# A vision tower with mixture of experts: gate taken from the residual sum, second norm's power ahead of the scatters, first weight split over two rounds

**Profiler page.** The page is one execution under the profiler, slowest core; times in us unless marked ns, Lnnn a source line. Parts: engine busy times, 40 slices in busy tenths (PEclk is TensorE's granted clock), DMA queues, the critical chain, the costliest instruction groups (busy, mean ns, idle before and its releaser), DMA issues.

```text
span 300.4 us, 6118 instructions
## 1 busy us (share of the span) xinstructions
PE 243.4 (81%) x2272; PEld 221.2 (74%) x2272; DVE 188.9 (63%) x582; ACT 134.3 (45%) x308; POOL 134.3 (45%) x159
## 2 busy tenths in 40 slices
PE   0977897999999999548621199999999999999950
PEld 0766695899898989436411199998989898989940
DVE  4233454468686887555446168888787979797710
ACT  1020544254454587324105055657484848483410
POOL 6000413044445454764033033575757666666164
PEclk9999999799999999955765579999999999999995
DMA  7912293222434252501010654466747383303033
GB/s 201 351 47 78 41 329 91 71 58 89 116 119 147 93 179 73 195 0 38 18 53 19 204 205 151 169 196 159 214 141 220 135 247 111 37 2 37 2 37 37
DMA packets 14758, 35.38 MB, mean 118 GB/s; under 512 B 3397, under 2 KB 7434, under 8 KB 12682
## 3 DMA queue, kind: packets, MB, share of 16 engines
q1 hardware_dynamic: 11402, 30.66, 30.8%
q0 software_dynamic: 3328, 4.34, 8.3%
HBM read 25.00 MB, written 7.90 MB: 109 GB/s over the span
## 4 chain that ended last, share of the span: by engine, by line
PE 48%; DVE 17%; SPq 11%; DMA 8%; POOL 6%; issue 4%; ACT 3%; POOLq 1%; ACTq 0%; DVEq 0%
DVE hid_lo L766 7%; DVE hid_hi L764 6%; PE psum L816 6%; SPq L238 6%; PE psum L992 5%; PE psum L993 5%; PE psum L994 5%; PE psum L837 4%; PE psum L850 3%; PE psum L796 3%; DMA b_sb<-in_b 3%; PE psum L863 3%; PE psum L975 2%; POOL xbuf L372 2%; PE psum L873 2%
## 5 line engine op out<-in xcount | busy, mean ns | idle before, releaser
L334 POOL TENSOR_TENSOR w_lo<-w_sb,w_hi 128x512 fp32r<-128x512 f32 x32 | 41.0, 1284 | 38.4 <-ACT w_hi L414 38.4
L511 ACT ACTIVATE psum<-psum,b_sb 128x270 f32<-128x270 f32 x64 | 29.2, 457 | 43.4 <-PE psum L977 43.4
L390 POOL DMA_INDIRECT out<-yr,back x24 | 36.8, 1535 | 20.3 <-ACT yr L531 10.6
L975 PE MATMUL psum<-x_hi,w_hi 128*128 128x270 f32 x128 | 41.3, 323 | 1.6 <-issue 1.6
L992 PE MATMUL psum<-hid_hi,w_hi 128*128 128x270 f32 x128 | 37.7, 294 | 0.0
L976 PE MATMUL psum<-x_lo,w_hi 128*128 128x270 f32 x128 | 37.3, 292 | 0.0
L977 PE MATMUL psum<-x_hi,w_lo 128*128 128x270 f32 x128 | 37.3, 291 | 0.0
L994 PE MATMUL psum<-hid_hi,w_lo 128*128 128x270 f32 x128 | 36.8, 288 | 0.0
L993 PE MATMUL psum<-hid_lo,w_hi 128*128 128x270 f32 x128 | 36.8, 288 | 0.0
L325 POOL TENSOR_TENSOR rstd<-var,half 128x1 f32<-128x1 f32 x24 | 13.6, 567 | 46.9 <-DVE var L575 23.0
L764 DVE CAST hid_hi<-psum 128x270 fp32r<-128x270 f32 x64 | 27.9, 436 | 7.3 <-ACT psum L511 7.3
(11 more groups left out here) (135 smaller groups left out, 511.9 us busy)
## 6 DMA issues: line engine op xcount, KB each, us to landing
w_sb<-in_w SPq DMA_DIRECT2D x16, 1024.0 KB, 5.2
x_sb<-in_xh SPq DMA_DIRECT2D x8, 384.0 KB, 4.0
xbuf<-empty SPq DMA_DIRECT2D x8, 260.0 KB
xg<-xbuf SPq DMA_DIRECT2D x8, 260.0 KB
kblk<-kT SPq DMA_DIRECT2D x64, 32.0 KB, 2.0
out<-h_sb SPq DMA_DIRECT2D x8, 128.0 KB
wt_sb<-in_wt SPq DMA_DIRECT2D x1, 768.0 KB, 5.5
wk_sb<-in_wk SPq DMA_DIRECT2D x1, 512.0 KB, 7.8
```

The source lines that it names most:

```text
L334: pool.tensor_tensor(w1_lo[:, e % 2, c], w1_sb[:, e % 2, c], w1_hi[:, e % 2, c], ALU.subtract).then_inc(w1_split, 1)
L390: pool.indirect_dma_start(out=out[:, :], out_offset=bass.IndirectOffsetOnAxis(ap=back[0:n, e % 2, t:t + 1], axis=0), in_=yr[0:n, e % 2, t, ...
L511: act.activation(h, h, ACT.Gelu_apprx_tanh, bias=b1_sb[:, e, j:j + 1]).then_inc(h_done, 1)
L975: pe.matmul(h, w1_hi[:, r, k], x_hi[:, r, c, :], start=(c == 0), stop=False)
```

**Timings so far.**

| what | value |
|---|---|
| median time of 3 runs | 302.23 us (301.57 to 304.88) |
| the profiled execution's own time | 302.4 us |
| its span in the profile | 300.4 us |
| TensorE matmul busy | 243.4 us (81%) |
| VectorE busy | 188.9 us (63%) |
| ScalarE busy | 134.3 us (45%) |
| GpSimd busy | 134.3 us (45%) |

**Reference program.**

```python
h = _L0_tok_ref(x, L0_tok_W, L0_tok_b)
h = h + _L0_attn_ref(_layernorm(h), ...)
h = h + _L0_ffn_ref(_layernorm(h), ...)

def _L0_ffn_ref(x, Wg, W1, b1, W2, b2):
    ...
    probs = softmax(xf @ Wg)
    topv, topi = top_k(probs, K)
    gates = topv / sum(topv)
    eidx = topi.reshape(-1)
    oh = one_hot(eidx, e)
    pos = sum(cumsum(oh, axis=0) * oh, axis=-1) - 1
    keep = pos < cap
    dest = where(keep, eidx * cap + pos, e * cap)
    buf = zeros((e * cap + 1, d)).at[dest].set(repeat(xf, K, axis=0))
    expert_in = buf[:e * cap].reshape(e, cap, d)
    h = gelu(einsum('ecd,edh->ech', expert_in, W1) + b1[:, None, :])
    y = einsum('ech,ehd->ecd', h, W2) + b2[:, None, :]
    ...  # rows are gathered back, weighted with gates * keep, and summed
```

**Modification.** Four things change. The gate's logits are taken from the residual sum h itself, with a gate weight whose column mean has been subtracted (wgc), and the factor of the norm is applied as the scale of the exponential; the column sum comes from a matmul with ones at the start. GpSimd's scatters of a group are issued one round later, behind the next group's power of the second norm and ahead of its spreading of the probabilities. The weight of expert 0 is rounded by ScalarE one round earlier (at the end of round 5), and split by GpSimd in two chunks in each of rounds 6 and 7, where four chunks stood in round 7. The routing is written with fewer VectorE operations: the running count starts at the experts' offsets, its addition stands behind the send indices, and the matmul with ones runs before the one that needs the selection.

```diff
...
@@ -190,11 +190,11 @@
         pw_act, pw_pool = sem("pw_act"), sem("pw_pool")
         ot_ready, wo_done, wo_read = (sem(n) for n in ("ot_ready", "wo_done", "wo_read"))
 
-        lno_var, lno_rstd, ln2_var, ln2_rstd, x2_ready, x2t_done, x2t_ready, lg_done, ld_ready, le_ready = (
-            sem(n) for n in ("lno_var", "lno_rstd", "ln2_var", "ln2_rstd", "x2_ready", "x2t_done",
+        lno_var, lno_rstd, ln2_var, ln2_rstd, hn_ready, x2t_done, x2t_ready, lg_done, ld_ready, le_ready = (
+            sem(n) for n in ("lno_var", "lno_rstd", "ln2_var", "ln2_rstd", "hn_ready", "x2t_done",
                              "x2t_ready", "lg_done", "ld_ready", "le_ready"))
-        sel_ready, cum_done, cum_read, send_ready = (sem(n) for n in (
-            "sel_ready", "cum_done", "cum_read", "send_ready"))
+        sel_ready, cum_done, cum_read, send_ready, prev_ready, wg_sum, wg_ready = (sem(n) for n in (
+            "sel_ready", "cum_done", "cum_read", "send_ready", "prev_ready", "wg_sum", "wg_ready"))
         sent = [sem(f"sent{i}") for i in range(2)]
 
         meta_ready, w_half, w_ready, back_ready = (sem(n) for n in ("meta_ready", "w_half", "w_ready", "back_ready"))
@@ -238,7 +238,7 @@
                     sp.dma_start(kblk[j * HD:(j + 1) * HD, j, :, :], kT[j * HD:(j + 1) * HD, :, :]).then_inc(kblk_in, 16)
 
             def blank_slots():
-                sp.wait_ge(made, 15)
+                sp.wait_ge(made, 16)
                 for e in range(E):
                     whole, rest_ = slots(xbuf, e * CAP)
                     sp.dma_start(whole, empty[:, 0:SP2, :]).then_inc(zeroed, 16)
@@ -307,12 +307,14 @@
                       allow_small_or_imprecise_dtypes=True).then_inc(made, 1)
             pool.iota(empty[:, SP2, D:D + 1], pattern=[[1, 1]], base=N + SP2 * P, channel_multiplier=1,
                       allow_small_or_imprecise_dtypes=True).then_inc(made, 1)
+            pool.iota(prev[0:1, :], pattern=[[CAP, E]], base=0, channel_multiplier=0,
+                      allow_small_or_imprecise_dtypes=True).then_inc(made, 1)
             pool.affine_select(out=ident[:, :], in_=ident[:, :], compare_op=ALU.not_equal, fill=1.0, base=0,
                                pattern=[[-1, P]], channel_multiplier=1).then_inc(made, 1)
 
             pool.affine_select(out=same[:, :, :], in_=same[:, :, :], compare_op=ALU.is_ge, fill=0.0, base=0,
                                pattern=[[-S, GI], [0, S]], channel_multiplier=1).then_inc(made, 1)
-            pool.wait_ge(made, 15)
+            pool.wait_ge(made, 16)
             pool.affine_select(out=same[:, :, :], in_=same[:, :, :], compare_op=ALU.is_ge, fill=0.0, base=S - 1,
                                pattern=[[S, GI], [0, S]], channel_multiplier=-1).then_inc(made, 1)
             pool.affine_select(out=upper[:, :], in_=upper[:, :], compare_op=ALU.is_gt, fill=0.0, base=0,
@@ -327,8 +329,8 @@
             def embed_power(g):
                 power(ln1_var, ln1_rstd, var1[:, g % 2:g % 2 + 1], rstd1[:, g % 2:g % 2 + 1], g)
 
-            def split_first(e):
-                for q in range(WQ):
+            def split_first(e, first, last):
+                for q in range(first, last):
                     pool.wait_ge(w1_rounded, e * WQ + q + 1)
                     c = slice(q * W1C, (q + 1) * W1C)
                     pool.tensor_tensor(w1_lo[:, e % 2, c], w1_sb[:, e % 2, c], w1_hi[:, e % 2, c],
@@ -352,16 +354,16 @@
                 a, b, c, d = t, t - 1, t - 2, t - 3
                 if d >= 0:
                     power(ln2_var, ln2_rstd, var[:, 1:2], rstd[:, 1:2], d)
+                if d >= 1:
+                    send_rows(d - 1)
                 if 0 <= b < G:
                     spread_probs(b)
                 if 0 <= c < G:
                     power(lno_var, lno_rstd, var[:, 0:1], rstd[:, 0:1], c)
-                if d >= 0:
-                    send_rows(d)
                 if a + 2 < G:
                     embed_power(a + 2)
-                if a == G - 1:
-                    split_first(0)
+                if G - 2 <= a < G:
+                    split_first(0, 2 * (a - G + 2), 2 * (a - G + 3))
 
             def send_rows(g):
 
@@ -377,6 +379,7 @@
             embed_power(1)
             for t in range(G + 3):
                 tick(t)
+            send_rows(G - 1)
 
             def add_rows(e):
                 pool.wait_ge(yr_ready, (e + 1) * 2)
@@ -393,7 +396,7 @@
 
             for e in range(E):
                 if e + 1 < E:
-                    split_first(e + 1)
+                    split_first(e + 1, 0, WQ)
                 if e >= 1:
                     add_rows(e - 1)
             add_rows(E - 1)
@@ -472,7 +475,8 @@
                     queries_out(a)
                 if d >= 0:
                     act.wait_ge(ld_ready, d + 1)
-                    act.activation(le[:, :], ld[:, :], ACT.Exp).then_inc(le_ready, 1)
+                    act.wait_ge(ln2_rstd, d + 1)
+                    act.activation(le[:, :], ld[:, :], ACT.Exp, scale=rstd[:, 1:2]).then_inc(le_ready, 1)
                 if 0 <= b < G:
                     spread_probs(b, 0, WACT // 2)
                 if 0 <= c < G:
@@ -484,7 +488,7 @@
                     spread_probs(b, WACT // 2, WACT)
                 if a + 1 < G:
                     columns_out(a + 1)
-                if a == G - 2:
+                if a == G - 3:
                     act.wait_ge(emb_done, G)
                     for q in range(WQ):
                         round_first(0, q)
@@ -594,6 +598,11 @@
             then(dve.tensor_tensor(neglam[:, 0:1], lam_e[:, 1:2], lam_e[:, 0:1], ALU.subtract))
             then(dve.tensor_scalar(neglam[:, 1:2], neglam[:, 0:1], -LAMBDA_INIT, None, ALU.add))
             dve.wait_ge(made, MADE)
+            dve.wait_ge(wg_sum, 1)
+            for c in range(DC):
+                ins = dve.scalar_tensor_tensor(out=wgc[:, c, :], in0=bank[7][:, D:D + E], scalar=-1.0 / D, in1=wg_sb[:, c, :],
+                                               op0=ALU.mult, op1=ALU.add)
+            ins.then_inc(wg_ready, 1)
 
             def norms_open(g):
                 dve.wait_ge(wo_done, g + 1)
@@ -606,8 +615,9 @@
             def norms_middle(g):
                 dve.wait_ge(lno_rstd, g + 1)
                 dve.wait_ge(wo_read, g + 1)
-                then(dve.scalar_tensor_tensor(out=h_sb[:, g, :], in0=t1[:, :], scalar=rstd[:, 0:1], in1=h_sb[:, g, :],
-                                              op0=ALU.mult, op1=ALU.add))
+                dve.scalar_tensor_tensor(out=h_sb[:, g, :], in0=t1[:, :], scalar=rstd[:, 0:1], in1=h_sb[:, g, :],
+                                         op0=ALU.mult, op1=ALU.add).then_inc(hn_ready, 1)
+                dve.wait_ge(hn_ready, g + 1)
                 then(dve.bn_stats(stat[:, 1, :], h_sb[:, g, :]))
                 then(dve.bn_aggr(mv[:, 1, :], stat[:, 1, :]))
                 dve.tensor_scalar(var[:, 1:2], mv[:, 1, 1:2], EPS, None, ALU.add).then_inc(ln2_var, 1)
@@ -617,7 +627,7 @@
                 if g >= 2:
                     dve.wait_ge(sent[g % 2], 16 * K * (g // 2))
                 dve.tensor_scalar(xrow[:, g % 2, 0:D], h_sb[:, g, :], mv[:, 1, 0:1], rstd[:, 1:2],
-                                  ALU.subtract, ALU.mult).then_inc(x2_ready, 1)
+                                  ALU.subtract, ALU.mult)
                 dve.tensor_copy(xrow[:, g % 2, D:D + 1], token[:, g:g + 1])
 
             def route_open(g):
@@ -637,14 +647,13 @@
                 dve.tensor_scalar(oh[:, 0, :], iota8[:, :], topf[:, 0:1], None, ALU.is_equal)
                 n = did(dve.tensor_scalar(oh[:, 1, :], iota8[:, :], topf[:, 1:2], None, ALU.is_equal))
                 m = did(dve.tensor_tensor(gs[:, 0:1], top[:, 0:1], top[:, 1:2], ALU.add))
-                if g >= 1:
-                    dve.wait_ge(cum_done, g)
-                    settled(m)
-                    n = did(dve.tensor_tensor(prev[:, :], prev[:, :], sel[:, :], ALU.add))
                 settled(m)
                 m = did(dve.reciprocal(gs[:, 1:2], gs[:, 0:1]))
                 settled(n)
+                if g >= 1:
+                    dve.wait_ge(prev_ready, g)
                 dve.tensor_tensor(sel[:, :], oh[:, 0, :], oh[:, 1, :], ALU.add).then_inc(sel_ready, 1)
+                then(dve.tensor_scalar(limit[:, :], topf[:, :], float(CAP), float(CAP), ALU.mult, ALU.add))
 
                 settled(m)
                 dve.tensor_scalar(xrow[:, g % 2, D + 2:ROW], top[:, 0:K], gs[:, 1:2], None, ALU.mult)
@@ -672,14 +681,11 @@
                 cum = bank[7][:, D + E:D + 2 * E].unsqueeze(1).broadcast_to([P, K, E])
                 dve.tensor_tensor(junk[:, :, :], oh[:, :, :], cum, ALU.mult).then_inc(cum_read, 1)
                 dve.wait_ge(cum_read, g + 1)
-                then(dve.reduce_sum(pos[:, :], junk[:, :, :], AX.X))
-                dve.tensor_scalar(keep[:, :], pos[:, :], float(CAP), None, ALU.is_lt)
```

(37 more changed lines are left out.)

**Effect.** Change in run time: -2.7%.

The changed kernel took 294.47 us in the median of 4 runs (293.71 to 296.19), the kernel before beside it 302.80 us: a ratio of 0.9726, 95% interval 0.9654 to 0.9798. That is 8.3 us faster, where 13.2 us were forecast, and the median lies 1 us above the range.

A forecast was written before the change was run, and what follows sets the result against it. TensorE was taken to bound the middle rounds, latency chains the last three rounds and the wait before the experts. Savings 5.5 + 1.5 + 3.9 + 3 - 0.7 = 13.2 us gave 289.0 us, between 285.5 and 293.5.

The forecast's parts named there:

- a gain of 1.5 us from the clock: Round of the old stall, mean granted clock 0.72: 9.79 us of TensorE work would be about 7 at full clock; 1.5 us taken.
- the gate's part: Last round: gating from the residual sum saves 3.2 us, shorter routing and counting about 0.7; the round before, 3 us.
- 0.7 us at the start: At the start, the column sum of the gate weight adds about 0.7 us behind the last small load.
- The way to slower that the forecast named: Scatters before GpSimd's probability sum reach past the softmax, delaying five rounds by 3 us and more: about 305 us; slower 0.03.
- the order of scatters and power: Last round: scatters ahead of the power, 3.67 us from send indices to gate's transposes; the round before has the same order.
- rounding and splitting fit into idle time of ScalarE and GpSimd: Earlier rounds and the wait before the second norm's variance: expert 0's weight work fits there, so the power runs at once.
- the 5.5 us of the old stall: VectorE idle 5.56 us for the normalised row behind GpSimd's 4.91 us split; about 5.5 us come back.

**Why the time fell, and why by less than forecast.**

**What made the kernel faster.** The time fell because the routing chain of the last rounds got shorter and because expert 0's weight split left the front of the second norm's power. The first is the larger part. In the traces of the two kernels (a round is measured between the first VectorE operations on two output projections, the last up to the landed scatter) the last two rounds are 6.38 us shorter, and the two rounds in which the split now stands 2.06 us. Run by run: the kernel before with only the split moved behind the last scatter took 297.96 us (302.41 before beside it), so the split out of the way is worth 4.45 us. With the gate from the residual sum, the shorter routing and all else of the change added, it took 291.84 us, another 6.1 us. Before, the transposes of the gate waited for the scatters, the power and the normalised row on GpSimd and VectorE; after, they wait for the residual sum alone.

**Why it was less than forecast.** The traces miss the forecast by 6.9 us, and 4.9 us of that stand in rounds 7 and 8. There the moved split collided with VectorE, which cost 3.9 us, and a gain of 1.5 us from the clock did not come.

**Right: the place and the size of the gate's part.** The forecast gave 3.9 us to the last round (3.2 from the gate's input, 0.7 from shorter routing) and 3 us to the one before, less 0.7 us at the start. In the traces the last round lost 3.99 us and the one before 2.39 us, and the start grew by 1.06 us. In the last round the way from the first operation on the output projection to the gate's transposes fell from 6.04 to 2.63 us, and the way from there to the send indices from 6.86 to 6.29 us. No run has the new gate input or the shorter routing alone, so this parting is read from the traces. The middle rounds grew by only 0.09 us each (14.14 to 14.23 us); TensorE is busy in all of that time. The way to slower that the forecast named, scatters that reach past the softmax, did not come about: in rounds 7 and 8 GpSimd was done with them and stood idle for 1.01 us, waiting for VectorE, before the probability sum.

**No gain seen: the order of scatters and power.** The forecast took the scatters ahead of the power for the cost in the last round and the gate's new input for the cure; the change also put the power first. With the gate on the residual sum, putting the scatters back ahead of the power left the time at 291.77 us against 291.84 us. In the kernel before the scatters do stand in the chain, as the gate waits there for the power behind them; no run moved them alone.

**Wrong: that rounding and splitting fit into idle time of ScalarE and GpSimd.** This is the step that failed first. The forecast put two chunks of the split one round earlier and two into GpSimd's wait for the variance of the second norm, so that the power would run at once and 5.5 us come back. GpSimd had the time, and the power did run at once; but the variance came late, as the forecast looked only at the engine that does the work. While GpSimd subtracts two arrays in SBUF, VectorE's operations with two inputs in SBUF wait until the subtraction at hand has ended. Two such operations on two columns each stood beside the two chunks in each of the two rounds and took about 1.22 us instead of 0.16 us. In round 7, where nothing was expected, the chain then ran through VectorE, and the round took 13.07 us instead of 11.81. In round 8 the 5.5 us of the old stall came back less 2.1 us of the new one. With fills of zeros, which only write, of at least the same total length in place of the subtractions the operations took 0.16 us and the two rounds 11.82 and 11.39 us. With the split moved behind the last scatter the rounds took 11.80 and 11.72 us, 3.9 us less than in the changed kernel. That the two inputs in SBUF count is borne out by VectorE operations with one input there, which ran beside later subtractions at their usual 0.44 us. The Trainium skill states this in "SBUF — State Buffer", section "Who interferes with whom": a VectorE instruction with two SBUF inputs contends with a GpSimd instruction that reads SBUF, not with one that only writes it. The traces here agree in both halves, 1.22 us beside subtractions and 0.16 us beside fills.

**How much of that is in the time** is less sure than that it is there. The two kernels without the collision took 290.34 and 291.84 us; the changed kernel took 294.47 us in one set of runs and 292.27 us in another. The collision's 3.9 us stand in both traces of it, but the medians differ by 0.4 to 4.1 us, and the intervals of the ratios overlap. Other stretches vary by about a microsecond from one execution to the next and can hide a part of it: in the two traces of the changed kernel the start up to round 6 took 109.12 and 110.17 us, round 9 took 9.26 and 8.32 us, and the experts 134.61 and 133.47 us.

**Wrong: 1.5 us from a clock that no longer falls.** The forecast read the low clock of round 8 as the consequence of the one long wait. The long wait went, TensorE's longest pause in that round falling from 5.78 to 2.88 us, and the clock still fell: round 8 has a mean granted clock of 0.78 in the changed kernel and 0.89 with the split behind the last scatter, where the longest pause was 1.40 us. The output projection in it took about 2.1 us in both as before, instead of about 1.0 us in a middle round. When only the split was moved out of the kernel before, round 8 lost 5.37 us, no more than the wait itself. Rounds 8 and 9 have no projections of a new group, so TensorE has pauses in them whatever the split does. Eleven extra matmuls in each of the two rounds, added to the kernel with the split behind the last scatter, held the clock at 1.00; the rounds shrank from 11.72 to 10.77 and from 9.13 to 7.97 us, and the kernel took 288.43 us, against 291.84 us without them in the other set of runs. So in round 8, for which the term stood, a full clock was worth 0.95 us rather than 1.5, and the change did not earn it. In round 9 the clock was at 1.00 once without extra matmuls, in the trace with fills (7.19 us), so how much of its 1.16 us is theirs is open.

**The rest.** The experts took 1.08 us more than before (134.61 against 133.53 us) from the landed scatter to the end, for which no term stood. In the trace the first expert runs at half the clock longer, 5.5 us of matmuls before the level rises against 3.0 us. In the second trace of the changed kernel the level rose after 3.0 us, and the experts took 133.47 us, so this is a difference between executions and not one of the change. What sets the moment was not tried.

**To carry to other kernels.**

Before a piece of work is moved into an engine's idle time, look at what the other engines do in that stretch: for GpSimd work that reads SBUF, list VectorE's operations with two SBUF inputs there, however small they are, since each may wait for a whole GpSimd instruction. When a chain waits for two things in a row, ask which one it still needs after the change; reordering what it no longer waits for gives nothing. A clock that fell in a stretch need not come back with one removed stall: look for the other pauses of TensorE there before counting it.

**What the runs showed of the hardware.**

A VectorE operation of 128x2 elements, 0.16 us alone, took up to 1.23 us beside GpSimd's subtractions of 128x512 elements (1.28 us each) when both its inputs lay in SBUF, and 0.16 us beside GpSimd fills. One of 128x270 elements with one input in SBUF took 0.44 us beside such a subtraction and without one.

TensorE's granted clock is at one of two levels, 1.00 (2.4 GHz) and 0.50 (1.2 GHz). In the kernel with the split behind the scatters it fell in round 8 in the second of two pauses of 1.40 and 1.26 us with 1.6 us of matmuls between them: the mean was 1.00 up to the second pause, 0.83 in the stretch around it and 0.50 behind it. With matmuls in those pauses it stayed at the upper level, and the kernel took 288.43 us instead of 291.84 us (in two sets of runs): extra work on the engine that carries the chain made it faster.
